# Turning the gated up rows and the normalised x by transposing DMAs instead of TensorE

### Which function is being tuned?

```python
h = _L0_tok_ref(x, log_dt, log_w_real, w_imag, 512)   # state-space convolution kernel: 32 samples of 256 x 512
h = h + _L0_attn_ref(_layernorm(h))                   # scores = xn^T xn (512 x 512), softmax, context
h = h + _L0_ffn_ref(_layernorm(h), router_w, w1, w2, w3)
# attention:  scores = einsum('bci,bcj->bij', x, x); weights = softmax(scores); context = einsum('bij,bcj->bci', weights, x)
# experts:    top 2 of 8 by x @ router_w.T, gates = softmax of the two scores,
#             out = sum over the chosen experts of gate * (silu(x @ w1) * (x @ w3)) @ w2, matmuls in bfloat16
```

### What was edited?

The transposes `turn_hidden` and `turn_x` leave TensorE's stream, and the copies `copy_hidden`, `copy_xt_hi` (VectorE) and `copy_xt_lo` (ScalarE) are gone. SyncE issues four transposing DMAs per sample from SBUF to SBUF, each of 128 x 1024 two-byte elements (256 KB), in a fixed order with the load of h and the stores. ScalarE and GpSimd wait for the transposes to have read x_hi and x_lo before they write them again, and the first two scores wait for x_hi and x_lo themselves.

```diff
@@ SyncE
+                def turn_hidden(b, c):
+                    if not (isinstance(b, int) and b == 0):
+                        sp.wait_ge(down_ready, HC * b + c - 1)
+                        sp.sem_inc(sp_held, 1)
+                    sp.wait_ge(hidden_ready, 4 * b + 2 * c + 2)
+                    sp.sem_inc(sp_held, 1)
+                    sp.dma_start_transpose(W["hidden_t"][:, c, :, :], W["hidden"][:, c, :, :].rearrange("t e f -> t (e f)"))\
+                        .then_inc(hidden_t_here[c], DMA)
+                def turn_x(n):
+                    if t is not None:
+                        sp.wait_ge(context_ready, HC * t + HC)
+                        sp.sem_inc(sp_held, 1)
+                    sp.wait_ge((x_hi_ready, x_lo_ready)[n], HC * a + HC)
+                    sp.sem_inc(sp_held, 1)
+                    sp.dma_start_transpose(W[("xt_hi", "xt_lo")[n]][:].rearrange("j c k n -> j (c k) n"),
+                                           W[("x_hi", "x_lo")[n]][:].rearrange("n c l -> n (c l)")).then_inc(xt_here[n], DMA)
+                if v is not None:
+                    turn_hidden(v, 1)
                 if a is not None and not (isinstance(a, int) and a == 0):
                     sp.wait_ge(x_turned, HC * a)
                     sp.dma_start(W["h"][:], T["h_t"][:, bass.ds(a, 1), :, :].rearrange("a o m h -> a (o m) h"))\
                         .then_inc(h_here, DMA)
-                for b, c in ((v, 0), (v, 1)):
-                    if b is not None:
-                        sp.wait_ge(result_ready, HC * b + c + 1)
-                        sp.dma_start(out[...], row(b, c)).then_inc(stored, DMA)
+                if v is not None:
+                    store(v, 0)
+                if u is not None:
+                    turn_hidden(u, 0)
+                if v is not None:
+                    store(v, 1)
+                if a is not None:
+                    turn_x(0)
+                    turn_x(1)
@@ GpSimd, ahead of x_lo
+                        if c == 0 and not (isinstance(a, int) and a == 0):
+                            pool.wait_ge(xt_here[1], DMA * a)
@@ TensorE
                 def scores(i):
-                    if i == 0:
-                        pe.wait_ge(xt_hi_ready, t + 1)
-                    elif i == 1:
-                        pe.wait_ge(xt_lo_ready, t + 1)
+                    if i < 2:
+                        pe.wait_ge(x_hi_ready, HC * t + HC)
+                        pe.wait_ge(x_lo_ready, HC * t + HC)
+                        if not (isinstance(t, int) and t == 0):
+                            pe.wait_ge(h2_ready, HC * t - 1 + i)
...
                 def context(c):
                     if c == 0:
                         pe.wait_ge(p_lo_ready, LC * t + LC)
+                        for n in range(2):
+                            pe.wait_ge(xt_here[n], DMA * t + DMA)
...
                 def down(b, c):
-                    pe.wait_ge(hidden_t_ready, HC * b + c + 1)
+                    pe.wait_ge(hidden_t_here[c], DMA * b + DMA)
...
-                if v is not None:
-                    turn_hidden(v, 1)
...
-                if a is not None:
-                    turn_x("x_hi", 0, x_hi_ready, x_hi_turned)
                 if u is not None:
                     up(1, 1)
-                if a is not None:
-                    turn_x("x_lo", 1, x_lo_ready, x_lo_turned)
-                if u is not None:
-                    turn_hidden(u, 0)
@@ ScalarE
                 def normalise(n, b, c, source, hi, ready):
                     act.wait_ge(norm_ready[n], HC * b + c + 1)
+                    if n == 0 and c == 0 and not (isinstance(b, int) and b == 0):
+                        act.wait_ge(xt_here[0], DMA * b)
...
-                if a is not None:
-                    copy_xt_lo()
@@ VectorE
-                if v is not None:
-                    copy_hidden(v, 1)
...
-                if a is not None:
-                    copy_xt_hi()
                 if u is not None:
                     hidden(u, 1, 0)
-                    copy_hidden(u, 0)
```

More of the change, by code:

```diff
@@ L545, in tower @@
     turned16 = PS[6][:].bitcast(F16)
-    turned_b = PS[6][:].bitcast(BF16)
     weights_here = sem("weights_here")
@@ L556, in tower @@
     x_lo_ready = sem("x_lo_ready")
[L557 to L560, removed]
+    xt_here = [sem("xt_hi_here"), sem("xt_lo_here")]
     scores_ready = sem("scores_ready")
@@ L581, in tower @@
     hidden_ready = sem("hidden_ready")
-    hidden_turned = sem("hidden_turned")
-    hidden_t_ready = sem("hidden_t_ready")
+    hidden_t_here = [sem(f"hidden_t_here{c}") for c in range(HC)]
     down_ready = sem("down_ready")
@@ L591, in tower @@
     pool_held = sem("pool_held")
+    sp_held = sem("sp_held")
     def row(b, c):
@@ L614, in step, with store @@
             def step(t, u, v, a):
+                def store(b, c):
+                    sp.wait_ge(result_ready, HC * b + c + 1)
+                    sp.dma_start(out[bass.ds(b, 1), c * P:(c + 1) * P, :].rearrange("o p l -> (o p) l"),
+                                 row(b, c)).then_inc(stored, DMA)
+                def turn_hidden(b, c):
[16 more added lines that the diff above has]
+                    turn_hidden(v, 1)
                 if a is not None and not (isinstance(a, int) and a == 0):
@@ L620, in step @@
                         .then_inc(h_here, DMA)
-                for b, c in ((v, 0), (v, 1)):
-                    if b is not None:
-                        sp.wait_ge(result_ready, HC * b + c + 1)
-                        sp.dma_start(out[bass.ds(b, 1), c * P:(c + 1) * P, :].rearrange("o p l -> (o p) l"),
-                                     row(b, c)).then_inc(stored, DMA)
+                if v is not None:
[7 more added lines that the diff above has]
+                    turn_x(1)
             run(sp, step)
@@ L733, in context @@
                     last.then_inc(context_ready, 1)
[L735 to L745, removed]
                 def turn_y(c):
@@ L751, in turn_y @@
                         pe.wait_ge(yt_dve, u + 1)
-                    elif not (isinstance(u, int) and u == 0):
-                        pe.wait_ge(hidden_t_ready, HC * u - 1)
                     for n, part in enumerate(("y_hi", "y_lo")):
@@ L900, in gap_exp @@
                     S.activation(W["gap_exp"][:], W["gap"][:], ACT.Exp).then_inc(gap_exp_ready, 1)
[L902 to L905, removed]
                 def warm_exp():
@@ L1029, in hidden @@
                     last.then_inc(hidden_ready, 1)
[L1031 to L1034, removed]
                 def add_context(c):
@@ L1042, in result @@
                     V.tensor_tensor(row(b, c), O_BANK[:], row(b, c), ALU.add).then_inc(result_ready, 1)
[L1044 to L1047, removed]
                 if t is not None:
```

### What did one profiled run look like?

How to read it: one execution, slowest core, us unless ns; L and a number is a source line. 1 busy time by engine, 2 the same in 40 slices (tenths; PEclk the granted TensorE clock), 3 DMA queues, 4 the chain that set the end, 5 groups by cost and what they waited for, 6 DMA issues and landing times.

```text
span 1115.7 us, 22895 instructions
## 1 busy us (share of the span) xinstructions
PE 999.6 (90%) x6818; PEld 604.1 (54%) x6912; DVE 909.1 (81%) x2350; ACT 731.1 (66%) x1205; POOL 393.6 (35%) x617
## 2 busy tenths in 40 slices
PE   0039999679999999999999999999999999999996
PEld 0039899435555555555555555555555555555553
DVE  8989999457888888888888888888888888888885
ACT  5536666556677777766767776676677667666653
POOL 1436666633333333333333333333333333333311
PEclk9999999889999999999999999999999999999999
DMA  1002222640110000000000000000000000000101
GB/s 34 0 24 66 64 66 63 76 76 29 39 39 38 38 38 38 38 38 38 38 38 38 38 38 38 38 38 38 38 38 38 38 38 38 38 38 38 44 21 38
DMA packets 34417, 45.19 MB, mean 41 GB/s; under 512 B 12640, under 2 KB 22240, under 8 KB 34400
## 3 DMA queue, kind: packets, MB, share of 16 engines
q1 hardware_dynamic: 24912, 41.84, 10.3%
q0 software_dynamic: 9488, 3.15, 2.5%
HBM read 15.09 MB, written 16.78 MB: 29 GB/s over the span
## 4 chain that ended last, share of the span: by engine, by line
PE 56%; ACT 8%; issue 8%; DVE 6%; POOL 4%; POOLq 0%; ACTq 0%; DVEq 0%
PE bank L64 12%; PE bank L784 10%; PE bank L805 5%; PE bank L730 5%; PE bank L732 5%; PE bank L731 5%; PE bank L696 4%; PE bank L697 4%; PE bank L698 4%; ACT yt L871 3%; ACT x_hi L894 2%; DVE stats L965 2%; ACT p_hi L876 2%; POOL scale L653 2%; PE bank L768 1%
## 5 line engine op out<-in xcount | busy, mean ns | idle before, releaser
L784 PE MATMUL bank<-up,yt 128*128 128x512 bf16 x961 | 232.9, 379 | 3.4
L651 POOL TENSOR_SCALAR scale<-moments 128x1 f32<-128x1 f32 x128 | 28.3, 221 | 522.4 <-DVE moments L968 519.6
L518 PE MATMUL mix<-p,q 128*128 128x128 f32 x512 | 103.5, 284 | 78.5 <-DVE q L475 78.5
L784 PEld LDWEIGHTS bank<-up,yt 128*128 128x128 f16 x1024 | 98.8, 98 | 100.0 <-DVE hidden L1025 0.6
L1025 DVE SCALAR_TENSOR_TENSOR hidden<-bank,gates,silu 128x128 bf16<-128x128 f32 x512 | 140.7, 343 | 1.6 <-ACT silu L881 1.5
L876 ACT ACTIVATE p_hi<-bank 128x512 f16<-128x512 f32 x128 | 76.1, 594 | 83.4 <-PE bank L64 79.5
L518 PEld LDWEIGHTS mix<-p,q 128*128 128x128 f32 x512 | 79.0, 195 | 83.8 <-issue 83.8
L805 PE MATMUL bank<-down,hidden_t 128*128 128x512 bf16 x481 | 116.1, 383 | 3.4 <-DVE hidden_t L1033 1.7
L881 ACT ACTIVATE silu<-bank 128x512 f32<-128x512 f32 x128 | 76.3, 596 | 56.1 <-PE bank L784 55.7
L985 DVE TENSOR_TENSOR p_lo<-bank,p_hi 128x512 f16<-128x512 f32 x128 | 88.3, 690 | 18.2 <-ACT p_hi L876 17.1
L518 PE MATMUL mix<-p,q_part 128*128 128x128 f32 x512 | 100.3, 278 | 0.0
(11 more groups left out here) (162 smaller groups left out, 2165.1 us busy)
## 6 DMA issues: line engine op xcount, KB each, us to landing
out<-h_t SPq DMA_DIRECT2D x64, 256.0 KB, 2.0
h<-h_t SPq DMA_DIRECT2D x31, 512.0 KB, 2.9
c<-in_c SPq DMA_DIRECT2D x128, 64.0 KB, 2.2
up<-in_w POOLq DMA_DIRECT2D x16, 128.0 KB, 4.2
down<-in_w POOLq DMA_DIRECT2D x1, 1024.0 KB, 10.1
h_t<-in_log_dt SPq DMA_DIRECT2D x1, 128.0 KB, 2.9
h_t<-in_w_imag SPq DMA_DIRECT2D x2, 64.0 KB, 2.5
h_t<-in_log_w_real SPq DMA_DIRECT2D x2, 64.0 KB, 2.3
```

The lines of the kernel that those rows point to most:

```text
L518: last = nc.tensor.matmul(PS[2 * p + s][:, h * P:(h + 1) * P], W[term][s][:, h, :, :].rearrange("p a1 a0 -> p (a1 a0)"), W["p"][p][:, :, s ...
L784: last = mm(F[2 * half + w][:], W["yt"][:, c, 0, k, :], W["up"][:, k, half, w, :], start=(k == 0), stop=(k == LC - 1))
```

### How long did it take before?

| what | value |
|---|---|
| median of 3 runs | 1117.68 us (1117.09 to 1118.62) |
| the profiled execution's own time | 1117.56 us |
| its span | 1115.7 us |
| TensorE matmul busy | 999.6 us (90%) |
| VectorE busy | 909.1 us (81%) |
| ScalarE busy | 731.1 us (66%) |
| GpSimd busy | 393.6 us (35%) |
| mean DMA rate | 41 GB/s |
| granted TensorE clock, mean | 0.99 of full speed |

### What happened to the run time?

Change in run time: +0.46%.

The changed kernel takes 1122.40 us, median of five runs (1119.90 to 1122.82), and the kernel before 1117.61 us in the same comparison: a ratio of 1.0046, with a 95% interval of 1.0035 to 1.0058. It is slower by 4.8 us, although TensorE lost 51.5 us of busy time (999.6 to 948.1), VectorE 54.5 us and ScalarE 27.9 us.

A forecast was written before the change was run, and what follows sets the result against it. It took a chain of latencies, with which TensorE only ties, to bound each 27.40 us sample. About 3 us gained from ties, a similar loss at the added wait and +3 us at the end gave +3 us: 1121 us, range 1112 to 1215.

The forecast's parts named there:

- TensorE only ties with a chain of latencies: Steady loop, context add to exponential: y moments, GpSimd's scale, normalise and table load run back to back; removed work lies off it.
- A gain of 0.1 us per sample from ties: Steady loop: TensorE reaches the y turn earlier but then waits; at most 0.1 us per sample gained, about 3 us in all.
- A similar loss, about 3 us, at the wait ahead of the x normalise: Steady loop: the wait added ahead of the x normalise loses a sum similar to the ties' gain of about 3 us.
- Up to 3 us per transpose, all four hidden: Four 256 KB transposes per sample on one queue: if each takes up to 3 us, all are hidden and h lands in time.
- About 3 us lost at the end: Last sample, nothing covering: two turns replace 0.61 + 0.68 us by 2 to 3 us each, about +3 us.

### Why the prediction came out right, and where its sum did not

The forecast was 1121 us, slower by a little, and 1122.4 us was measured, against 1117.6 us before.

**Main cause.** One sample of the loop is a chain of latencies that runs through all engines, and the removed transposes and copies were beside it, not on it. So taking 51.5 us of busy time from TensorE and 54.5 us from VectorE gained nothing in the loop. The change made that chain longer in two places: 0.08 us per sample at the x normalise, where a second wait was added, and 0.11 us at the second context add, where VectorE's instructions had moved. A sample went from 27.40 to 27.58 us. With the added wait asked for one stage earlier and four idle one-column memsets put where the copies had been, and every transposing DMA kept, a sample took 27.39 us and the kernel 1117.35 us, a ratio to before of 0.9999 (0.9989 to 1.0009).

**That TensorE only ties with a chain of latencies: right.** From the second context add to the first exponential it is 6.47 us with and without the turns, over the y moments, GpSimd's scale, the normalise and the table load. TensorE now waits up to 0.8 us for the y rows and up to 0.7 us for the probabilities in each sample. With all four groups of transposes put back on TensorE, their results unread, a sample took 27.56 us, no longer than without them (27.57 us). That TensorE had the largest share of the chain of waits in the page before (56%) was a tie shown as a cause: after the change it is 33% there, and the sample is no shorter.

**A gain of 0.1 us per sample from ties: wrong.** No link of the chain became shorter by more than 0.02 us.

**A similar loss, about 3 us, at the wait ahead of the x normalise: right in size.** The link grew by 0.08 us, and over about 28 turns of the loop that is 2.3 us. It is not that ScalarE waits for the DMA: xt_hi has long landed. The wait for GpSimd's shift moved from the normalise itself to a register instruction that works out the other wait's count, and the normalise comes behind that. In the unrolled samples outside the loop, where that count is a constant and the normalise carries the wait for the shift, it starts 0.30 us after the shift as before the change; in the loop it was 0.37 us, and with the added wait asked for one stage earlier 0.30 us again. The Trainium skill's page "Perfetto Trace Analysis", section "Identifying Dependency Chains", says that an instruction that waits on several engines may get separate semaphore instructions ahead of it. The built program agrees: with the two waits exchanged, the wait for the shift stands on such an instruction, and the normalise starts 0.36 us after the shift.

**Up to 3 us per transpose, all four hidden: right.** They landed in 2.7 us, but for two in the first samples (3.27 and 5.24 us). In the loop no engine waited for one; TensorE waited for two of them in all, 0.92 and 1.84 us, and these are at the end of the run.

**About 3 us lost at the end: mis-sized.** The second turn of the last sample took 2.86 us from the gated rows (end at 1110.06) to the down projection (1112.92), against 2.30 us before (1108.38 to 1110.68). From the last gates to the last result it is 12.68 us and was 12.39 us. So the term is 0.3 us. I had set 0.61 us of turn and 0.68 us of copy against the DMA, but the old way also stood 0.76 us behind the down projection ahead of it (TensorE began the turn at 1109.14) and spent 0.25 us in handovers between the engines. The first of the two turns is partly covered by the last up projections.

**The term that was missing.** The release of the second context add, +0.11 us in nearly every turn, or about 3 us in all, was in no term. That the total still came close is luck. The forecast had a gain and a loss of 3 us in the loop and 3 us at the end. Measured were no gain, losses of 2.3 and about 3 us in the loop, and 0.3 us at the end: 5.6 us, against 4.8 us between the medians (3.9 to 6.5 us by the interval). In the two traces the loss is 4.94 us from the second sample's add to the last one's, where the two loop terms give 5.3. Starting the first scores without the turn of x gained nothing there: of the tower's first sample 1.06 us were saved, and 1.03 us were lost again in the next.

### What carries over to other kernels?

Before moving work off the busiest engine, follow one loop turn from an instruction to its next occurrence, link by link; work that only fills the waits of that chain can be moved at no gain, and after the move the busy share falls while the time stays. Put a new wait on an instruction that has slack, not on one that the chain is waiting for: one more wait there cost 0.08 us per turn, and asking for it one stage earlier cost nothing. When every link of a chain is unchanged but one, and that one does not answer to its neighbours, look at what moved in that engine's instruction stream.

### What did the runs show that I had not expected?

VectorE's start behind a wait depended on what else stood in its stream. The wait of the second context add stands on a register instruction, and the add is the next one. With that wait as the 448th of VectorE's instructions in the built program the add started 0.63 us after the start of the last context matmul, 0.87 us in the first turn of the loop; as the 456th, with the old copies or with idle memsets in their place, it started after 0.52 or 0.53 us in every turn. It stayed at 0.63 us with transposes put back behind it on TensorE, with SyncE's wait for the same count taken away, and with ScalarE's waits in another order. That other instructions of VectorE's stream set it is shown by the memsets. They moved the place of the wait and lengthened the loop's body at once, and no run separates the two; that it is a fetch of instructions is only argued, from the longer first turn. The memsets also shift VectorE's own times by a little, but it had been idle for over a microsecond ahead of the add in all these kernels. The Trainium skill's page "Runtime: NRT & Kernel Launch", section "Instruction fetch mechanics", says that an engine's instructions are fetched in blocks of 256 while it runs, that crossing a boundary is mostly hidden, and that a branch out of the fetched window stalls; no run here shows where a block ended.

A transposing DMA of 256 KB took SyncE's queue 1.23 us and landed after 2.7 us, a little less than the plain copy of 512 KB (2.9 us).

The two executions shown also differ near the end for another reason. View of windows of the kernel before (stretch in us, its length, busy us and instructions of TensorE, its weight loads, VectorE, ScalarE and GpSimd, granted clock, DMA share, GB/s):

```profile
1086.00:1091.00 5.00, 2.46 (x19) 1.41 (x19) 4.21 (x12) 2.79 (x5) 2.17 (x4) 1.00 0.00 0
1091.00:1095.00 4.00, 4.00 (x22) 1.95 (x20) 0.80 (x2) 1.67 (x3) 1.15 (x1) 0.57 0.01 4
```

The same view of the kernel after:

```profile
1095.00:1098.00 3.00, 2.78 (x24) 1.69 (x24) 1.26 (x2) 1.96 (x4) 1.16 (x1) 1.00 0.39 87
```

The rows of TensorE there, in the timeline before:

```profile
1090.84 0.38 PE L64 MATMUL bank<-ident,y_hi 128*128 128x128 f16 x4 [2.49 <-POOL y_lo L674]
...
1091.43 3.42 PE L805 MATMUL bank<-down,hidden_t 128*128 128x512 bf16 x8
```

And in the timeline after:

```profile
1095.06 0.38 PE L64 MATMUL bank<-ident,y_hi 128*128 128x128 f16 x4 [2.98 <-POOL y_lo L702]
...
1095.50 1.89 PE L812 MATMUL bank<-down,hidden_t 128*128 128x512 bf16 x8
```

Before, TensorE had stood idle for 2.49 us, and the next down projection ran mostly at the lower of its two clock levels (1.2 GHz of 2.4): its eight matmuls took 3.42 us. After, it had stood idle for 2.98 us at the same point and kept the full clock: 1.89 us. It is not the change that decides this: of the eight kernels traced, five show the lower clock there (granted 0.55 to 0.63 of full speed, 3.0 to 3.5 us for the down projection), four of them with the transposing DMAs, and three the full clock and 1.89 us. Idle times of 2.98 and 2.99 us stand ahead of both. These 1.53 us (3.42 less 1.89) and 0.73 us of the token mixing part, which also differs between executions, are most of why these two spans are only 2.3 us apart while the medians are 4.8 us apart, and why the loop was compared by its period.
